# A two-layer graph network: ScalarE prepares one-hots for VectorE in layer 0 and weighs them in the last block

**Trace summary.** How to read it: one execution, slowest core, us unless ns; L and a number is a source line. 1 busy time by engine, 2 the same in 40 slices (tenths; PEclk the granted TensorE clock), 3 DMA queues, 4 the chain that set the end, 5 groups by cost and what they waited for, 6 DMA issues and landing times. The chain is left out here.

```text
span 4708.4 us, 122772 instructions
## 1 busy us (share of the span) xinstructions
PE 3463.0 (74%) x30053; PEld 2898.7 (62%) x30053; DVE 3569.0 (76%) x15234; ACT 805.3 (17%) x1961; POOL 3171.9 (67%) x3260
## 2 busy tenths in 40 slices
PE   0188888888426777777730599999999978888862
PEld 0166666666425666666620488899889967767652
DVE  4588888888428999999982588888888856666642
ACT  0033333333300000000000122222222211111110
POOL 0177777775177777777767677777777368777772
PEclk9999999998657777776655699889898899999975
DMA  2344444443236777777723544444444168888875
GB/s 106 107 139 138 138 139 138 138 139 110 72 91 184 209 210 209 210 208 210 209 86 110 154 107 107 107 107 104 109 105 107 58 213 277 280 280 282 279 222 144
DMA packets 514147, 746.53 MB, mean 159 GB/s; under 512 B 101045, under 2 KB 363306, under 8 KB 512848
## 3 DMA queue, kind: packets, MB, share of 16 engines
q1 hardware_dynamic: 278476, 396.39, 26.3%
q0 software_dynamic: 86048, 182.32, 17.4%
q10 hardware_dynamic: 149494, 166.69, 11.5%
HBM read 567.52 MB, written 177.38 MB: 158 GB/s over the span
## 5 line engine op out<-in xcount | busy, mean ns | idle before, releaser
L1014 POOL DMA_INDIRECT gath<-z_table,src_g x2225 | 2254.4, 1013 | 709.1 <-issue 667.2
L1096 PE MATMUL ps_q<-q_part,low_hot 128*128 128x98 bf16 x9375 | 724.4, 249 | 288.2 <-DVE low_hot L1128 275.5
L1096 PEld LDWEIGHTS ps_q<-q_part,low_hot 128*128 128x128 bf16 x9375 | 609.0, 121 | 403.7 <-DVE low_hot L1128 403.7
L1136 DVE SCALAR_TENSOR_TENSOR picked<-high_row,high_e,ps_q 128x98 bf16<-128x98 f32 x3125 | 787.9, 311 | 24.4 <-PE ps_q L1096 1.3
L1507 PE MATMUL ps_a<-high_hot,low_hot 128*128 128x98 f32 x4096 | 721.1, 331 | 31.9 <-DVE high_hot L1550 16.6
L612 POOL TENSOR_TENSOR product<-edge_f,v_edge 128x320 f32<-128x320 f32 x630 | 601.1, 973 | 207.5 <-DVE r_e L725 207.1
L1507 PEld LDWEIGHTS ps_a<-high_hot,low_hot 128*128 128x128 f32 x4096 | 634.1, 228 | 118.8 <-issue 45.4
L1550 DVE TENSOR_SCALAR high_hot<-count_row,digit_c,alpha_c 128x98 f32<-128x98 f32 x2048 | 696.4, 340 | 0.7 <-issue 0.6
L1746 PE MATMUL ps_w<-rows,hot 128*64 128x128 f32 x4500 | 586.0, 281 | 129.5 <-DVE hot L1771 67.8
L1549 DVE TENSOR_SCALAR low_hot<-count_row,digit_c 128x128 f32<-128x128 f32 x2048 | 578.7, 283 | 120.0 <-PE ps_a L1507 58.6
L687 PEld LDWEIGHTS ps_s<-hot,hid 128*65 128x65 f32 x6300 | 447.7, 139 | 347.7 <-ACT hid L625 273.7
(11 more groups left out here) (309 smaller groups left out, 2452.1 us busy)
## 6 DMA issues: line engine op xcount, KB each, us to landing
rows<-stage SPq DMA_DIRECT2D x456, 320.0 KB, 3.9
edge_f<-in_ea ACTq DMA_DIRECT2D x636, 160.0 KB, 2.3
low_b<-lo_tab SPq DMA_DIRECT2D x625, 160.0 KB
stage<-gath SPq DMA_DIRECT2D x193, 320.0 KB
stage<-gath ACTq DMA_DIRECT2D x148, 320.0 KB
gath<-z_table,src_g POOLq DMA_INDIRECT x2225
stage<-gath POOLq DMA_DIRECT2D x104, 320.0 KB, 4.6
ea<-in_ea SPq DMA_DIRECT2D x636, 40.0 KB, 2.1
```

What stands on the lines that cost most here:

```text
L1014: pool.indirect_dma_start(rows[:, j, :], None, z_table, bass.IndirectOffsetOnAxis(ap=src_g[:, t:t + 1], axis=0)).then_inc(rows_in, 16)
L1096: ins = pe.matmul(ps_q[u][:, j * HI:(j + 1) * HI], low_hot[:, u, j * P:(j + 1) * P], q_part[:, k, :], start=(k == 0), stop=(k == 2))
L1136: ins = v.scalar_tensor_tensor(out=picked[:, u, j, :], in0=high_row[:, :], scalar=high_e[:, bass.ds(t, 1)], in1=ps_q[u][:, j * HI:(j + 1) ...
```

**Old kernel.**

| | us or share |
|---|---|
| median of 3 runs (lowest, highest) | 4713.17 (4698.64, 4713.92) |
| profiled execution, its time and span | 4710.01, 4708.4 |
| granted TensorE clock, mean | 0.841 |
| PE busy | 3463.0 (74%) |
| DVE (VectorE) busy | 3569.0 (76%) |
| ACT (ScalarE) busy | 805.3 (17%) |
| POOL (GpSimd) busy | 3171.9 (67%) |
| first and last matmul of layer 0 on the one-hots | 212.1 and 1151.3 |
| first and last matmul of the last block on the one-hots | 3796.5 and 4602.9 |

**Task.**

```python
h = relu(layernorm(x))
e0 = silu(edge_attr_16 @ W_emb + b_emb) @ W_lin + b_lin
x = x + (h + segment_sum(e0, dst))
h = relu(layernorm(x))
z = h @ Wn.T
logits = z[src] @ a_src + z[dst] @ a_dst + (edge_attr_64 @ We.T) @ a_e
e = leaky_relu(logits, 0.2)
ex = exp(e - segment_max(e, dst)[dst])
alpha = ex / segment_sum(ex, dst)[dst]
x = x + segment_sum(alpha[:, None] * z[src], dst)
```

**Patch.** Three things are changed. A window's base, which VectorE reads into a register, is no longer checked at run time. In layer 0 ScalarE computes the five offsets of a group (destination less the window's base), six steps ahead, and VectorE compares them with the columns in a plain tensor_tensor in place of a scalar_tensor_tensor. In the last block VectorE's multiplication of the one-hot by alpha is gone, and ScalarE does it, in five activations of 128x64 with alpha's column as the scale.

```diff
         def base_at(eng, g):
-            return eng.value_load(base_row[0:1, bass.ds(g, 1)], min_val=0, max_val=n_nodes - 1)
+            return nc.s_assert_within(eng.value_load(base_row[0:1, bass.ds(g, 1)]), 0, n_nodes - 1,
+                                      skip_runtime_bounds_check_because="the row holds nodes")
...
+                    def offset(u, g, col):
+
+                        act.activation(offs[:, u, :], dst_e[:, bass.ds(g * TILES, TILES)], ACT.Identity,
+                                       bias=neg_base[:, bass.ds(col, 1)]).then_inc(offset_set, 1)
...
                             act.wait_ge(summed, s + 1)
                             silu(s + 1, u + 1)
+                            act.wait_ge(hot_set, s + 1)
+                            alone(act)
+                            offset(u, i * RING + (u + RING), i * RING + (u + RING))
                             act.wait_ge(product_set, s + 1)
                             alone(act)
                             load_features(act, i * RING + (u + RING), u)
...
-                    def one_hot(u, g, col):
-
-                        v.scalar_tensor_tensor(out=hot[:, u], in0=dst_e[:, bass.ds(g * TILES, TILES)].unsqueeze(2).to_broadcast([P, TILES, W]),
-                                               scalar=neg_base[:, bass.ds(col, 1)], in1=cols[:, :, :], op0=ALU.add,
-                                               op1=ALU.is_equal).then_inc(hot_set, 1)
+                    def one_hot(s, u):
+
+                        v.wait_ge(offset_set, s + 1)
+                        v.tensor_tensor(hot[:, u], cols[:, :, :], offs[:, u, :].unsqueeze(2).to_broadcast([P, TILES, W]),
+                                        ALU.is_equal).then_inc(hot_set, 1)
...
                             b = base_at(v, s)
-                            one_hot((u + HALF) % RING, i * RING + (u + HALF), i * RING + (u + HALF))
+                            one_hot(s + HALF, (u + HALF) % RING)
                             finish(s, u, s, b)
...
+                    def weigh(s, u, g):
+
+                        act.wait_ge(equal_set, s + 1)
+                        for j in range(TILES):
+                            ins = act.activation(hot[:, u, j, :], hot[:, u, j, :], ACT.Copy,
+                                                 scale=alpha_e[:, bass.ds(g * TILES + j, 1)])
+                        ins.then_inc(hot_set, 1)
+
+                    def copy(s, u):
+
+                        act.wait_ge(summed, s + 1)
+                        act.activation(window[:, u % THALF, :], ps_s[u % THALF][:, 0:D], ACT.Copy).then_inc(copied, 1)
...
+                    with act.Fori(0, MAIN - 1) as i:
                         for u in range(TRING):
...
+                            copy(i * TRING + u, u)
+                            weigh(i * TRING + (u + THALF), (u + THALF) % TRING, i * TRING + (G0 + u + THALF))
...
-                    def weigh(s, u, g):
-
-                        v.wait_ge(equal_set, s + 1)
-                        v.tensor_tensor(hot[:, u], hot[:, u], alpha_e[:, bass.ds(g * TILES, TILES)].unsqueeze(2).to_broadcast([P, TILES, W]),
-                                        ALU.mult).then_inc(hot_set, 1)
...
                             equal((u + THALF) % TRING, ahead, ahead)
                             add(s, u, b)
-                            weigh(s + THALF, (u + THALF) % TRING, ahead)
```

More of the change, by code:

```diff
@@ L544, in bass_gnn @@
                 product = tensor(c, "product", [P, HALF, TILES, K64])
+                offs = tensor(c, "offs", [P, RING, TILES])
                 cols = tensor(c, "cols", [P, TILES, W])
@@ L554, in bass_gnn @@
                     sem(c, n) for n in ("embedded", "activated", "summed", "added"))
-                hot_set = sem(c, "hot_set")
+                offset_set, hot_set = sem(c, "offset_set"), sem(c, "hot_set")
                 product_set, r_set = sem(c, "product_set"), sem(c, "r_set")
@@ L637, in _ @@
                     act.wait_ge(const0, 3)
+                    for u in range(RING):
+                        offset(u, u, u)
                     act.activation(h0[:, :], xn[:, 0, :], ACT.Relu, bias=shift0[:, 0:1], scale=rstd0[:, 0:1]).then_inc(h0_set, 1)
@@ L654, in _ @@
                         silu(s + 1, u + 1)
+                        g = group_of(act, entry_at(act, u))
+                        act.wait_ge(hot_set, s + 1)
+                        offset(u, g, n_groups + u)
                         act.wait_ge(product_set, s + 1)
-                        load_features(act, group_of(act, entry_at(act, u)), u)
+                        load_features(act, g, u)
                     next_h0(M // RING - 1)
@@ L663, in _ @@
                             silu(s + 1, u + 1)
+                            g = group_of(act, entry_at(act, i * RING + (u + RING)))
+                            act.wait_ge(hot_set, s + 1)
+                            alone(act)
+                            offset(u, g, i * RING + (n_groups + u + RING))
                             act.wait_ge(product_set, s + 1)
                             alone(act)
-                            load_features(act, group_of(act, entry_at(act, i * RING + (u + RING))), u)
+                            load_features(act, g, u)
                         next_h0(i + M // RING)
@@ L728, in _ @@
                     for u in range(HALF):
-                        one_hot(u, u, u)
+                        one_hot(u, u)
                     v.memset(acc[:, 0:n_pad // 2], 0.0).then_inc(zeroed, 1)
@@ L747, in _ @@
                         for u in range(RING):
-                            one_hot((u + HALF) % RING, group_of(v, entry_at(v, i * RING + (u + HALF))),
-                                    i * RING + (n_groups + u + HALF))
                             entry = entry_at(v, i * RING + u)
+                            one_hot(i * RING + (M + u + HALF), (u + HALF) % RING)
                             finish(i * RING + (M + u), u, group_of(v, entry), base_of(v, entry))
@@ L1718, in _ @@
                 def _(act):
-                    n = tail_iterations(act)
-                    with act.Fori(0, n) as i:
-                        for u in range(TRING):
-                            s = i * TRING + u
-                            act.wait_ge(summed, s + 1)
-                            act.activation(window[:, u % THALF, :], ps_s[u % THALF][:, 0:D], ACT.Copy).then_inc(copied, 1)
+                    x = tail_extra_rounds(act)
+                    x0 = first_extra(act)
+                    def weigh(s, u, g):
[7 more added lines that the diff above has]
+                        act.activation(window[:, u % THALF, :], ps_s[u % THALF][:, 0:D], ACT.Copy).then_inc(copied, 1)
+                    for u in range(THALF):
+                        weigh(u, u, G0 + u)
+                    with act.Fori(0, MAIN - 1) as i:
+                        for u in range(TRING):
+                            copy(i * TRING + u, u)
+                            weigh(i * TRING + (u + THALF), (u + THALF) % TRING, i * TRING + (G0 + u + THALF))
+                    for u in range(TRING):
+                        s = (MAIN - 1) * TRING + u
+                        copy(s, u)
+                        if u < THALF:
+                            weigh(s + THALF, u + THALF, G0 + s + THALF)
+                        else:
+                            weigh(s + THALF, u - THALF, group_of(act, entry_at(act, extra_at(act, x0, u - THALF), G0), G0))
+                    with act.Fori(0, x) as i:
+                        for u in range(TRING):
+                            s = i * TRING + (MAIN * TRING + u)
+                            copy(s, u)
+                            weigh(s + THALF, (u + THALF) % TRING,
+                                  group_of(act, entry_at(act, extra_at(act, x0, i * TRING + (u + THALF)), G0), G0))
                 @block.tensor
@@ L1781, in _ @@
                         equal(u, G0 + u, G0 + u)
-                        weigh(u, u, G0 + u)
                     with v.Fori(0, MAIN - 1) as i:
```

**Forecast.** The prediction took VectorE and GpSimd together to bound layer 0, and GpSimd alone the last block's end. Layer 0's 45 us and the last block's 25 us less gave 4645 us, range 4580 to 4715 us.

**After the run.** The kernel now needs 1.6% less time.

| | before | after |
|---|---|---|
| median (lowest, highest), us | 4713.55 (4698.64, 4715.24), 4 runs | 4634.64 (4630.94, 4637.35), 4 runs |
| ratio to before, 95% interval | 1 | 0.9835 (0.9817 to 0.9852) |
| layer 0, first to last matmul on the one-hots | 212.6 to 1151.4: 938.8 us | 214.3 to 997.2: 782.9 us |
| last block, from GpSimd's first instruction in it (an IOTA) to the last stage's first load | 3787.3 to 4666.5: 879.2 us | 3630.3 to 4588.3: 958.0 us |

The 79 us are the difference of two large terms: layer 0 is 156 us shorter, the last block 79 us longer. What lies between them kept its length (2635.9 us before, 2633.1 us after). The first and last times here are those of the matmuls; 212.1 and 1151.3 us in the table before are those of their weight loads.

A forecast was written before the change was run, and what follows sets the result against it.

The forecast's parts named there:

- its two terms: Layer 0 45 us shorter from less issue time and a shorter one-hot; last block 25 us shorter from faster gathers.
- 45 us were left of 148 us: Layer 0: 45 us of 148 us gained, as part of the issue time comes back as waiting for GpSimd.
- 110 us of issue time: Layer 0: VectorE idles 110 us on issue before the one-hots, and the removed check is part of that.
- 38 us for the shorter operation: Layer 0: the plain tensor_tensor one-hot is some 0.06 us shorter, 38 us over 630 steps.
- ScalarE's new offset: Layer 0: ScalarE has room for the offset it now computes; no size given.
- 25 us for faster gathers: Last block: without VectorE's weighing, 520 GpSimd gathers gain some 0.05 us each on average, about 25 us.
- the old pace: Last block: 1.78 us a step before the change; ScalarE's five activations and copy, 1.8 us, would about match it.
- strongest way to a slower kernel: Last block: five activations at 0.39 us each make a 2.2 us step, past GpSimd; kernel about 4790 us.

**Why the prediction's time was right and its two terms were wrong.**

The main cause of the gain is the check that VectorE no longer makes on a window's base. Taken out alone, it brought the kernel from 4711.45 to 4523.32 us, more than twice the gain of the whole change (4634.64 us). The main cause of what was lost again is the weighing on ScalarE: with it put back to VectorE and the rest kept, the kernel took 4527.19 us, 107 us less. The predicted 4645 us lay 10 us from the measured time by luck: two errors of about 100 us cancelled.

- **Layer 0: the mechanism was half seen, the size was wrong.** The prediction held that VectorE and GpSimd hold each other up, and that part of VectorE's idle issue time would therefore come back as waiting for GpSimd, so that 45 us were left of 148 us (110 us of issue time and 38 us for the shorter operation). Layer 0 gave 156 us. The step that failed is that GpSimd was taken as a pace-setter, though its own row showed 207 us of idle time, waiting for VectorE's reductions. Both waited on a loop that ran through VectorE's register work. The check's 190 + 23 ns brought this work from 404 to 617 ns, of which VectorE's reduction hides 470 ns. The gap that was left let GpSimd's product start before the one-hot, which then took 1.06 us where one that started first took 0.55 us. With the check alone away, layer 0 fell from 938.8 to 765.6 us.

- **The new form of the one-hot (a plain tensor_tensor on ScalarE's offsets): right in kind, of no use beside the rest.** Alone it gave layer 0 48 us (the forecast had 38 us for the shorter operation). On top of the missing check it gave nothing: layer 0 took 782.8 us with both and 765.6 us with the check alone. With the check alone away TensorE is busy 739 of 740 us of layer 0, so a shorter one-hot has little to win. The prediction gave ScalarE's new offset room; yet with only this part made VectorE waited 91.2 us for the offsets. With both parts ScalarE has an activation more on the way to silu's output: TensorE's weight loads waited 101.1 us for that output in place of 72.1 us. That this is where the 17 us went fits, but was not tried.

- **Contention between the two engines: seen in the trace.** A one-hot took 0.53 to 0.55 us where it started before GpSimd's product, and 1.06 us where the product had started first. The Trainium skill says in "SBUF — State Buffer", section "SBUF: two separate sides", that VectorE's operations with two SBUF inputs and GpSimd's operations that read SBUF exclude each other from a shared pair of ports, and the one that starts first keeps it. These durations agree, and so does the new order: with the one-hot first it is the product that takes longer, 1107 ns as the median in place of 863 ns.

- **The last block: the wrong sign.** The prediction had GpSimd set the end, before and after, and counted 25 us for faster gathers. Before the change that was so. The gathers did gain: 784 us from the first to the last became 745 us (756 us with the weighing put back, so most of this came from the missing check). But the end passed to the steps, whose mean rose from 1.79 us ((4603.5 − 3799.0) / 449) to 2.10 us, and the block grew from 879 to 958 us.

- **The price of ScalarE's work was over-estimated, and yet the step got longer.** The prediction added 5 × 0.30 + 0.27 = 1.8 us and found that about the old pace. The five follow each other every (1.30 − 0.333) / 4 = 0.242 us, so that the sum is 1.5 us. The Trainium skill gives in "ScalarE: Activation LUTs", section "What ACT_TABLE_LOAD costs", 186 ns plus 0.833 ns per element, 93 ns more for a pointer operand, and an overlap of 93 ns: an estimate of 332 ns for one and 239 ns from start to start, which agrees with the 333 and 242 ns here. The failed step is to compare an engine's sum with the old pace at all. ScalarE was busy 138 of 200 us. What counted is the order: VectorE built and ScalarE weighed a one-hot at the same lead of three steps, so the weighing waited for a one-hot just begun in 250 of 453 steps (204.8 us), and the window's copy stood behind it in ScalarE's order. At the end of each round of six steps TensorE waited for that copy: it idled 2.22 us in place of 0.67 us, and the two groups of matmuls behind took 3.34 us in place of 2.50 us, as its granted clock fell with the idle time (0.89 on average in place of 1.00; its levels are 2.4 and 1.2 GHz). With VectorE's one-hots built one step earlier and nothing else changed, a step took 1.61 us, the clock was 0.99, and the kernel took 4517.5 us.

- **The prediction's strongest way to a slower kernel had the right place and the wrong reason.** It priced the activations at 0.39 us each, 2.2 us a step, past GpSimd's end. The step came out at 2.10 us, though an activation cost 0.242 us.

**What to carry to other kernels.**

When work moves to an idle engine, follow the loop through its instruction order before adding up its busy time: a producer and a consumer with the same lead have no slack between them, and giving the producer one more step cost nothing here and was worth 117 us (4634.64 to 4517.5 us). Register work between two instructions costs what the running instruction does not hide, and where two engines hold each other up, a gap of 0.3 us cost 0.5 us more here, by handing the turn to the other. An engine with 207 us of waiting in its row, as GpSimd had in layer 0, is not the limit there, however long its operations are.

**What was not expected of the hardware.**

- A run-time check of one loaded value occupied VectorE's queue for 190 + 23 ns, beside 305 ns for the load itself; 624 of them in layer 0, taken out, made it 173 us shorter.
- Without the check the last block became shorter too, by 22 us (879 to 857 us; with ScalarE's offsets alone, which leave this block as it was, it took 888 us), although GpSimd sets its end and has no such check. The sum of the gathers' times over the kernel fell by 25.5 us (2254.4 to 2228.9 us). VectorE and TensorE run ahead sooner there, and TensorE then waits for the gathered rows (64.8 us in place of 27.8 us), which leaves GpSimd longer beside an idler VectorE; that this is the reason was not tried.
- The missing weighing, to which the prediction put down the faster gathers, brought little that can be told from noise. With the check away the block took 852 us with the weighing on VectorE, and 838 us without it (and with one step more of lead). These 14 us are little more than the 9 us by which an unchanged block differed, and the runs of the two kernels overlap (4523.82 to 4529.17 and 4509.21 to 4534.88 us).
